# An attention loop with a router behind it: router and choice moved one step, inverse roots and scatters reordered, running sums taken out of the ranks' wait

## The edit

The router, the choice of experts, the ranks, the slot numbers and the scatters of batch b come one step sooner (lags 4 and 5 in place of 5 and 6), so the loop has 20 steps in place of 21. On VectorE, an even step now holds the heads' norm and then the choice; an odd step x1 and its statistics and then the slot numbers. ScalarE copies the turned row behind the exponential of the decay in the even step. GpSimd takes the roots of x1 before it scatters, and both halves of a batch together, apart from batch 5, whose second half comes behind the roots of the heads in step 16. TensorE's ranks wait for `sel` alone: the sum over the first 128 tokens of a batch comes from one matmul more, in place of the second running sum, and VectorE's two running sums have a semaphore of their own, `counted`.

```diff
--- before.py
+++ after.py
@@ -231,7 +231,7 @@
         h_stats, h_rstd, x1_ready = sem("h_stats"), sem("h_rstd"), sem("x1_ready")
         x1_out, x1_stats, x1_rstd, row_ready = sem("x1_out"), sem("x1_stats"), sem("x1_rstd"), sem("row_ready")
         row_turned, rowT_ready = sem("row_turned"), sem("rowT_ready")
-        ranked = sem("ranked")
+        ranked, counted = sem("ranked"), sem("counted")
         router_done, picked, gexp_ready, placed = sem("router_done"), sem("picked"), sem("gexp_ready"), sem("placed")
         rows_out = [sem("rows_out0"), sem("rows_out1")]
         w_in = [sem(f"w_in{j}") for j in range(PIECES)]
@@ -247,7 +247,7 @@
         acc_in = [sem(f"acc_in{t}") for t in range(TT)]
 
         UNITS = NT
-        STEPS = UNITS + 5
+        STEPS = UNITS + 4
         NSMALL = 8
 
         def batch_at(step, lag):
@@ -436,16 +436,14 @@
                     for i in range(2):
                         last = nc.gpsimd.tensor_scalar(nb_1[:, i:i + 1], mv_1[:, i, 0:1], rs_1[:, i:i + 1], -1.0, ALU.mult, ALU.mult)
                     last.then_inc(x1_rstd, 1)
-                if step == UNITS + 1:
-                    scatter(5, [1])
-                if (b := batch_at(step, 6)) is not None:
-                    scatter(b, [0])
+                if (b := batch_at(step, 5)) is not None:
+                    scatter(b, [0] if step == UNITS - 1 else range(2))
                 if (b := batch_at(step, 2)) is not None:
                     pool.wait_ge(h_stats, b + 1)
                     link(nc.gpsimd.tensor_scalar(rs_h[:, :], mv_h[:, :, 1], LN_EPS, None, ALU.add))
                     nc.gpsimd.tensor_tensor(rs_h[:, :], rs_h[:, :], eps_half[:, 0:2], ALU.pow).then_inc(h_rstd, 1)
-                if (b := batch_at(step, 6)) is not None and b != 5:
-                    scatter(b, [1])
+                if step == UNITS:
+                    scatter(5, [1])
 
 
             pool.wait_ge(w_phase, 1)
@@ -556,11 +554,6 @@
 
             decay_exp(0)
             for step in range(STEPS):
-                if (b := batch_at(step, 5)) is not None:
-                    act.wait_ge(row_turned, b + 1)
-                    if b >= 1:
-                        act.wait_ge(router_done, b)
-                    nc.scalar.activation(rowT[:, :, :], ps_r.rearrange("p (k s) -> p k s", k=KC), ACT.Copy).then_inc(rowT_ready, 1)
                 if 0 <= step - 1 < UNITS:
                     act.wait_ge(oT_done, step)
                     if step >= 2:
@@ -576,10 +569,15 @@
                     last.then_inc(row_ready, 1)
                 if 2 <= step + 1 < UNITS:
                     diag_queries(step + 1)
-                if (b := batch_at(step, 6)) is not None and b <= 5:
+                if (b := batch_at(step, 5)) is not None and b <= 5:
                     pair_exp(b)
                 if step + 1 < UNITS:
                     decay_exp(step + 1)
+                if (b := batch_at(step, 4)) is not None:
+                    act.wait_ge(row_turned, b + 1)
+                    if b >= 1:
+                        act.wait_ge(router_done, b)
+                    nc.scalar.activation(rowT[:, :, :], ps_r.rearrange("p (k s) -> p k s", k=KC), ACT.Copy).then_inc(rowT_ready, 1)
                 if (b := batch_at(step, 0)) is not None:
                     act.wait_ge(state_done, b + 1)
                     if b >= 2:
@@ -595,7 +593,7 @@
                         act.wait_ge(h_stats, b)
                     nc.scalar.activation(o_sb[:, 0, :].rearrange("p (h n) -> p h n", h=NH), turned_sums, ACT.Copy
                                          ).then_inc(o_taken[0], 1)
-                if (b := batch_at(step, 5)) is not None and b >= 6:
+                if (b := batch_at(step, 4)) is not None and b >= 6:
                     pair_exp(b)
             nc.scalar.preload_act_table_set("gelu_and_others")
 
@@ -757,10 +755,11 @@
                                              topf[:, b % 2, :, :].unsqueeze(3).broadcast_to([P, 2, 2, E]), ALU.is_equal))
                 if b >= 1:
                     dve.wait_ge(ranked, b)
-                link(nc.vector.tensor_tensor(sel[:, :, :], hot[:, b % 2, :, 0, :], hot[:, b % 2, :, 1, :], ALU.add))
+                nc.vector.tensor_tensor(sel[:, :, :], hot[:, b % 2, :, 0, :], hot[:, b % 2, :, 1, :], ALU.add).then_inc(picked, 1)
+                dve.wait_ge(picked, b + 1)
                 link(nc.vector.tensor_tensor(before[:, 2 * b + 1, :], before[:, 2 * b, :], sel[:, 0, :], ALU.add))
                 nc.vector.tensor_tensor(before[:, 2 * b + 2, :], before[:, 2 * b + 1, :], sel[:, 1, :], ALU.add
-                                        ).then_inc(picked, 1)
+                                        ).then_inc(counted, 1)
 
             def earlier_keys(b):
 
@@ -831,13 +830,13 @@
                     nc.vector.tensor_tensor(cmat[:, u % 2, :], ps_s[:, :], decay[:, u % 2, :], ALU.mult).then_inc(c_ready, 1)
                 if (b := batch_at(step, 2)) is not None:
                     earlier_keys(b)
-                if (b := batch_at(step, 6)) is not None:
-                    slots_of(b)
                 if (b := batch_at(step, 2)) is not None:
                     heads_joined(b)
                 if (b := batch_at(step, 3)) is not None:
                     x1_of(b)
                 if (b := batch_at(step, 5)) is not None:
+                    slots_of(b)
+                if (b := batch_at(step, 4)) is not None:
                     routing(b)
                 if step < 3:
                     first_low([5 + step])
@@ -1040,21 +1039,26 @@
                     log_decay(step + 1)
                 if 0 <= step - 1 < UNITS:
                     turn_back(step - 1)
-                if (b := batch_at(step, 6)) is not None:
+                if (b := batch_at(step, 4)) is not None:
+                    pe.wait_ge(row_ready, b + 1)
+                    if b >= 1:
+                        pe.wait_ge(hot_ranked, b)
+                    for k in range(KC):
+                        for i in range(2):
+                            last = nc.tensor.transpose(ps_r[:, (2 * k + i) * P:(2 * k + i + 1) * P],
+                                                       row[:, b % ROWS, i, k * P:(k + 1) * P], ident[:, :])
+                    last.then_inc(row_turned, 1)
+                if (b := batch_at(step, 5)) is not None:
                     pe.wait_ge(picked, b + 1)
+                    if b >= 1:
+                        pe.wait_ge(counted, b)
                     for i in range(2):
-                        mm(ps_r[:, 64 + i * E:64 + (i + 1) * E], stri[:, :], sel[:, i, :], start=True, stop=False,
-                           skip_group_check=True)
-                        last = mm(ps_r[:, 64 + i * E:64 + (i + 1) * E], ones_b[:, :], before[:, 2 * b + i, :], start=False,
-                                  stop=True, skip_group_check=True)
+                        at = ps_r[:, 64 + i * E:64 + (i + 1) * E]
+                        mm(at, stri[:, :], sel[:, i, :], start=True, stop=False, skip_group_check=True)
+                        if i == 1:
+                            mm(at, ones_b[:, :], sel[:, 0, :], start=False, stop=False, skip_group_check=True)
+                        last = mm(at, ones_b[:, :], before[:, 2 * b, :], start=False, stop=True, skip_group_check=True)
                     last.then_inc(ranked, 1)
-                if (b := batch_at(step, 5)) is not None:
-                    pe.wait_ge(rowT_ready, b + 1)
-                    for i in range(2):
-                        for k in range(KC):
-                            last = mm(ps_r[:, i * E:(i + 1) * E], rowT[:, k, i * P:(i + 1) * P], wr_sb[:, k, :],
-                                      start=(k == 0), stop=(k == KC - 1), skip_group_check=True)
-                    last.then_inc(router_done, 1)
                 if (b := batch_at(step, 0)) is not None:
                     pe.wait_ge(kdec_ready, b + 1)
                     pe.wait_ge(v_ready, 2 * b + 2)
@@ -1066,14 +1070,12 @@
                                   v_aug[:, 2 * b, k * n:(k + 1) * n], start=True, stop=True)
                     last.then_inc(state_done, 1)
                 if (b := batch_at(step, 4)) is not None:
-                    pe.wait_ge(row_ready, b + 1)
-                    if b >= 1:
-                        pe.wait_ge(hot_ranked, b)
-                    for k in range(KC):
-                        for i in range(2):
-                            last = nc.tensor.transpose(ps_r[:, (2 * k + i) * P:(2 * k + i + 1) * P],
-                                                       row[:, b % ROWS, i, k * P:(k + 1) * P], ident[:, :])
-                    last.then_inc(row_turned, 1)
+                    pe.wait_ge(rowT_ready, b + 1)
+                    for i in range(2):
+                        for k in range(KC):
+                            last = mm(ps_r[:, i * E:(i + 1) * E], rowT[:, k, i * P:(i + 1) * P], wr_sb[:, k, :],
```

(2 more changed lines are left out.)

## The program it belongs to

```python
h = einsum('hst,htd->hsd', C / (normalizer + EPS), vh)          # C = (q k^T / sqrt(DH)) * D_mat, per batch and head
x = x + (h - mu) / sqrt(var + LN_EPS) * ln_scale                # norm over the joined heads
xf = layernorm(x).reshape(N, C)                                 # N = 2048
logits = xf @ Wr + br
topv, topi = top_k(logits, 2)
gates = softmax(topv)
sel = one_hot(topi).sum(1)
rank = cumsum(sel, axis=0) - sel                                # how many earlier tokens chose this expert
keep = (sel > 0) & (rank < cap)                                 # cap = 512
buf[e, rank] = token                                            # the table of each expert
xg = xf[buf];  h = gelu(xg @ W1 + b1);  out = h @ W2 + b2       # per expert
x = x + scatter_add(out * gate)
```

## Where the time went without the edit

| what | value |
|---|---|
| time before, median of 3 runs | 374.29 (373.77 to 374.59) |
| time of the profiled execution | 373.96 |
| its span | 372.2 |
| busy: PE, DVE, ACT, POOL | 302.1 (81%), 237.4 (64%), 195.6 (53%), 202.8 (54%) |
| mean granted TensorE clock | 0.919 |
| DMA | 43.00 MB, mean 116 GB/s |

### Its profile

How to read it: one execution, slowest core, us unless ns; L and a number is a source line. 1 busy time by engine, 2 the same in 40 slices (tenths; PEclk the granted TensorE clock), 3 DMA queues, 4 the chain that set the end, 5 groups by cost and what they waited for, 6 DMA issues and landing times.

```text
span 372.2 us, 6391 instructions
## 1 busy us (share of the span) xinstructions
PE 302.1 (81%) x2161; PEld 255.8 (69%) x2161; DVE 237.4 (64%) x633; ACT 195.6 (53%) x373; POOL 202.8 (54%) x272
## 2 busy tenths in 40 slices
PE   0696589898978762308999999999999999999970
PEld 0564357676666641306999998999989999998960
DVE  6751757999888998403665676765667656675320
ACT  1346556674676530303666665666656566665500
POOL 3460621337655574652833584855948559485670
PEclk9999569999999996555999999999999999999995
DMA  6940292002202212726535543455534542000110
GB/s 194 352 157 2 72 341 69 30 30 86 87 30 69 76 66 80 232 71 236 169 87 178 163 150 123 141 168 170 154 123 143 157 160 75 21 23 14 50 56 14
DMA packets 34248, 43.00 MB, mean 116 GB/s; under 512 B 4354, under 2 KB 27600, under 8 KB 34088
## 3 DMA queue, kind: packets, MB, share of 16 engines
q1 hardware_dynamic: 28648, 32.84, 27.9%
q0 software_dynamic: 4608, 9.53, 7.5%
q10 hardware_dynamic: 960, 0.23, 0.4%
HBM read 30.71 MB, written 14.81 MB: 122 GB/s over the span
## 4 chain that ended last, share of the span: by engine, by line
PE 60%; DVE 15%; issue 6%; POOL 6%; DMA 5%; ACT 3%; SPq 1%; POOLq 0%; DVEq 0%; ACTq 0%
PE ps_s L1116 25%; PE ps_a L1133 11%; PE ps_f L1133 5%; PE ps_o L1133 5%; DMA x_all<-in_x_dram 3%; POOL slots L420 3%; DVE cmat L831 3%; PE ps_x L1095 2%; PE ps_a L1147 2%; DVE x_all L811 1%; PE ps_f L944 1%; PE ps_o L1020 1%; PE ps_s L956 1%; DVE stat L795 1%; ACT row L574 1%
## 5 line engine op out<-in xcount | busy, mean ns | idle before, releaser
L888 DVE TENSOR_TENSOR w_lo<-w_raw,w_hi 128x512 fp32r<-128x512 f32 x56 | 44.7, 798 | 57.3 <-ACT w_hi L622 57.2
L616 ACT ACTIVATE g_f<-ps_s,b_cols 128x512 f32<-128x512 f32 x64 | 44.1, 688 | 63.5 <-PE ps_s L1116 63.2
L895 DVE TENSOR_TENSOR g_lo<-g_f,g_hi 128x512 fp32r<-128x512 f32 x64 | 50.8, 794 | 5.1 <-ACT g_hi L626 5.1
L1116 PE MATMUL ps_s<-x_hi,w_hi 128*128 128x512 f32 x128 | 52.1, 407 | 0.7 <-DVE x_lo L852 0.7
L481 POOL DMA_INDIRECT out_dram<-res,token x32 | 33.7, 1052 | 33.2 <-DVE res L879 26.4
L1116 PE MATMUL ps_s<-x_hi,w_lo 128*128 128x512 f32 x128 | 51.3, 401 | 0.0
L1116 PE MATMUL ps_s<-x_lo,w_hi 128*128 128x512 f32 x128 | 51.3, 400 | 0.0
L471 POOL DMA_INDIRECT acc<-out_dram,token x32 | 34.0, 1063 | 27.3 <-DMA out_dram<-res,token 19.0
L420 POOL DMA_INDIRECT slots<-row,slot_i x32 | 32.5, 1017 | 29.8 <-DVE row L738 22.9
L626 ACT ACTIVATE g_hi<-g_f 128x512 fp32r<-128x512 f32 x64 | 39.8, 622 | 0.3
L622 ACT ACTIVATE w_hi<-w_raw 128x512 fp32r<-128x512 f32 x56 | 34.8, 622 | 0.0
(11 more groups left out here) (214 smaller groups left out, 741.0 us busy)
## 6 DMA issues: line engine op xcount, KB each, us to landing
w_raw<-in_L_ffn_W_dram SPq DMA_DIRECT2D x64, 256.0 KB, 2.9
slots<-pad_row SPq DMA_DIRECT2D x1, 4160.0 KB, 15.6
xg<-slots SPq DMA_DIRECT2D x7, 520.0 KB, 3.9
x_all<-in_x_dram SPq DMA_DIRECT2D x4, 512.0 KB, 9.4
c_all<-in_ctx_dram SPq DMA_DIRECT2D x4, 512.0 KB, 9.9
out_dram<-x_all SPq DMA_DIRECT2D x8, 256.0 KB, 2.2
b_b<-in_L_ffn_b_dram SPq DMA_DIRECT2D x1, 1024.0 KB, 6.4
xg<-slots SPq DMA_DIRECT2D x4, 130.0 KB, 2.2
```

The lines of the kernel that those rows point to most:

```text
L616: nc.scalar.activation(g_f[:, g % 3, :], ps_s[:, (g % 2) * CAP:(g % 2 + 1) * CAP], ACT.Gelu, bias=b1_cols[:, g:g + 1]).then_inc(gelu_done, 1)
L888: nc.vector.tensor_tensor(w_lo[(e + 1) % 2][:, j, :], w_raw[:, j, :], w_hi[(e + 1) % 2][:, j, :].bitcast(F32), ALU.subtract).then_inc(w_lo ...
L895: nc.vector.tensor_tensor(g_lo[:, g % HJ, :], g_f[:, g % 3, :], g_hi[:, g % HJ, :].bitcast(F32), ALU.subtract).then_inc(g_lo_ready, 1)
L1116: last = mm(bank, a, b[:, s, k, :], start=(n == 0), stop=(n == 3 * KC - 1))
```

## Timing with the edit

The kernel now needs 2.8% more time.

The change made the kernel slower: 384.29 us, median of 4 runs (383.21 to 386.23), against 374.44 (373.77 to 374.78). The ratio is 1.0275, with a 95% interval of 1.024 to 1.0311. The profiled execution took 386.23, so a difference of two profiles shows some 2 us more than the medians do.

A forecast was written before the change was run, and what follows sets the result against it. VectorE was taken to bound the attention loop, working 10.94 of the 12.10 us of steps 10 and 11. Terms of -1.4, +0.5 and -0.3 us summed to -1.2, so 373.1 us was likeliest, in a range from 371.2 to 375.4.

The forecast's parts named there:

- The strongest way to the other side: Even steps: line from normed row to scores 0.4 us longer than thought, VectorE waits in seven pairs, about 376 us; slower: 0.21.
- The forecast gain of 1.2 us: Whole kernel: sum of the terms for the loop's pairs, the slot numbers of batch 0 and the drain, -1.2 us.
- Steps 4 and 5: Loop: slot numbers of batch 0, some 1.5 us of VectorE's work, enter a pair with 1.1 us idle; +0.5 us.
- The wait for the exponential of the gates: VectorE inside the slot numbers: a 0.35 us wait for ScalarE goes in each of about four pairs; -1.4 us.
- The drain: After the loop: x1 of batch 7 starts no sooner; ranks skip two running sums, one small matmul more, -0.3 us.

## Afterwards

### Why the prediction was wrong

**The main cause.** The prediction was 373.1 us, in a range from 371.2 to 375.4; the kernel took 384.29, 9.85 more than before. Most of it is TensorE's clock. With the router moved into the even step, TensorE waits there up to twice for ScalarE, in step 4 for 1.01 us for the normed row and 1.07 for the copy of the turned row. In the profiled execution, the slowest of four, the granted clock then fell from 1.00 to 0.50, that is from 2.4 to 1.2 GHz, in three of the six even steps with a router (4, 6 and 12). The products that follow, those of the values (with `cmat`) and of the scores, took 1.9 and 2.0 us in place of 1.1 each. They end the line of work that VectorE's next product waits for, and so VectorE stood idle for the scores for 8.4 us in the loop, where it was 0.4 before: the odd steps 7 and 13 took 6.2 and 7.0 in place of 4.4, the even step 12 took 9.1 in place of 7.4. With turns of the identity, which nothing needs, put into the two gaps, and nothing taken out, the kernel took 376.44, the clock stayed at 1.00 from step 1 to the end of the loop, and the wait for the scores was 0.4 again; that is 7.85 of the 9.85. With ScalarE's copy ahead of its exponential, which takes the second gap from 1.07 to 0.23 in step 4, it took 376.33.

The Trainium skill, in "TensorE: Matmul & The Clock Gate", section "What's actually happening", says that half rate is the default and that activity releases it. The trace agrees: in step 4 the clock fell to 0.50 behind two stretches of 2 us in which TensorE was busy for 1.00 and 0.93, and it came back to 1.00 after TensorE had been busy throughout. The Trainium skill's section "HAM oscillation — how this bites in real kernels" on the same page tells of a kernel that waits in each tile and falls to the lower rate again and again; here it was in three even steps of six.

**The step of the prediction that failed.** It summed durations of the trace at the full clock and asked only whether the line through row, copy, router, values and scores fits into the step; a change of the clock stood at nothing in the sum. Whether the line fits was answered well enough: it put the scores' end 7.2 us into a step. At the full clock, with the gaps filled and GpSimd's decayed keys moved away from the choice, they ended 6.98 into step 10, and every even step from step 6 on was set by VectorE at 7.40, the 7.4 that was put down for its work. What it did not ask is what two new waits in one step do to the clock that the durations assume. The strongest way to the other side had the right line and the wrong size: it thought of 0.4 us too much in a step and a time of about 376, where in step 4 the lower clock lengthened values and scores by 1.6 us together, and the three falls lasted 4 to 10 us. Against the kernel with filled gaps they cost 1.6 us (step 4), 2.3 (steps 6 and 7) and 4.2 (steps 12 and 13).

**What stays at the full clock.** The forecast gain of 1.2 us did not come without the falls either. With the gaps filled and the keys moved, the kernel took 374.81 against 374.54 for the kernel before, and the last `cmat` started at 135.68 against 133.81. Two terms made up for what was gained: steps 4 and 5, and step 14, which took 7.41 in place of 6.85. It now holds the choice where it held the slot numbers, and the sum had nothing for that.

**Steps 4 and 5.** The prediction added 0.5 us for the slot numbers of batch 0 that come into this pair, because it saw 1.1 us of idle time there. It took the pair to be the window from 66.70 to 78.90. But VectorE's product of step 4 starts at 68.55, and the pair is 10.37 long:

```profile
68.55:78.92 10.37, 10.05 (x100) 7.55 (x99) 9.71 (x33) 7.22 (x16) 4.54 (x10) 1.00 0.10 35
```

Only 0.66 us of it is idle. With the gaps filled, at the full clock, the pair takes 12.24, so the term is +1.9 and not +0.5. VectorE waits for the router in step 4 for 0.31 of it, and the scores end 7.8 us into that step, so here the line through the router is too long by some tenths at the full clock too. The section ahead of the prediction has the same wrong start of step 4.

**The wait for the exponential of the gates.** It was to give 0.35 us in each of about four pairs, 1.4 in all. In the kernel before VectorE has this wait in three steps, 1.0 us in all, and with the change it is gone. But in step 10 the even step grew from 7.29 to 7.85, while the odd one fell from 4.82 to 4.37. A part of both is that the choice and the slot numbers changed places: VectorE's busy time in step 11 fell from 4.54 to 4.13. The other part is that the choice now stands beside GpSimd's decayed keys, and one of VectorE's small operations lasted from 0.39 to 0.61 us in place of 0.14 or 0.16. With the keys moved, the pairs from step 8 to step 13 took 11.77 each, against 12.16, 12.11 and 11.98 before: 0.2 to 0.4 gained in each, 0.9 in all. The term was right in kind and a third too large, and a meeting of two engines that the prediction did not look for took it back in two of the three pairs: with the gaps filled and the keys not moved they took 12.22, 12.22 and 11.78.

**The drain.** The forecast was no gain for x1 of batch 7 and 0.3 at the ranks. x1 started 11.3 us behind the last `cmat` before, 12.0 after the change and 11.6 with the gaps filled and the keys moved, so there was no gain. From the start of the last `cmat` to the end of the first `x_lo` of table 0 it was 36.71 before, 37.38 after the change and 36.45 with the gaps filled. With the keys moved too it was 37.15, and with the ranks' part alone 36.10, but 36.21 in the kernel before with one wait more in the loop, where the drain is untouched. So single profiles differ by half a microsecond and more there, and a gain of 0.3 can't be told; the ranks' part alone took 374.35 against 374.27.

**What stays open.** The same two gaps, 1.05 and 1.07 us, stood in step 10 of the changed kernel and the clock stayed at 1.00. Which even step falls is not settled by these runs. The loss differs between executions, and the longer ones have the lower mean clock: 383.21 us at 0.890, 383.27 at 0.886, 385.31 at 0.882, 386.23 at 0.878. Step 0, ahead of every moved part, took 6.27 in the profile of the changed kernel and 6.14 with the gaps filled, in place of 5.42, at a mean clock of 0.56 and 0.57 in place of 0.66. What causes it was not tried. But with the gaps filled step 1 started at 54.98, and in the kernel before at 54.57, or at 54.82 and 55.13 where only later steps were altered. So no share of what is left can be put there.

### What to carry to other kernels

A schedule in which TensorE's line just fits at the full clock is not safe if the same change opens waits in that line: look for new waits of TensorE, read the granted clock beside its busy time in the trace, and price the line once at each level, by durations of the trace. Where a wait can't be moved, put the producer's copy ahead of its other work, or fill the gap with turns that nobody reads; here either gave back some 8 of 10 us. When two small parts of an engine's program change places, look at what the other engines do at the new place too. Cut a step at the starts of its first instruction in the trace, and not at round windows, before idle time in it is counted as room.

### What the runs showed of the hardware

- Two gaps of 1.01 and 1.07 us in one step were followed by a fall of the granted clock from 1.00 to 0.50, and gaps of 1.05 and 1.07 in another step were not. With ScalarE's copy first, gaps of 0.81 and 0.23 were followed by a fall, and gaps of 1.06 and 0.23 were not. In the kernel before, single gaps of 1.35 were not; with one wait more, the two single gaps of 2.50 and 2.34 both were. With the gaps filled, to 0.36 and 0.42 in step 4, no fall came.
- A fall lasted from 4 to 10 us, and cost from almost nothing to over 4 us. With the router begun 0.85 sooner it cost less than 0.1, and in the kernel before with one wait more it came with 0.4 and 0.5 us more in the step.
- VectorE's sum of two 128x8 bf16 tiles took 0.60 us, not 0.16, when it started 0.03 behind a product of GpSimd of 0.61 that reads two tiles; it ended with it, at 113.2 (steps with the gaps filled). Beside VectorE's `cmat`, which reads one tile of PSUM and one of SBUF, the same product cost neither anything, in the kernel with the keys moved as well:

```profile
104.73 1.22 DVE L830 TENSOR_TENSOR cmat<-ps_s,decay 128x1024 f32<-128x1024 f32 x1
```

```profile
105.16 0.61 POOL L408 TENSOR_TENSOR kdec<-c_all,kfac 128x256 f32<-128x256 f32 x1
```

The Trainium skill, in "SBUF — State Buffer", section "Who interferes with whom", says that a VectorE instruction with two SBUF inputs contends with a GpSimd instruction that reads SBUF, and that what they contend for is an exclusive lock. By the same section of the Trainium skill, a VectorE instruction with at most one SBUF input, outside the two-port modes, does not contend. The rows agree with both.
